# Edge passes of a graph network: TensorE runs step by step with fixed addresses, four selection buffers, ScalarE zeroes the banks, lane numbers in PSUM

### What is the reference?

```
x = x + GNN0(layernorm(x))      # three graph attention layers, 4 heads
x = x + FFN0(layernorm(x))      # mixture of experts
x = x + GNN1(layernorm(x))      # one weighted sum over the edges, then two matmuls
x = x + FFN1(layernorm(x))      # second mixture of experts

# one graph attention layer
h     = (x @ W).reshape(n, 4, 64)
e     = leaky_relu(al_s[src] + al_d[dst], 0.2)
alpha = exp(e - segment_max(e)[dst]) / segment_sum(...)
out   = segment_sum(alpha * h[src], dst)
# GNN1
neighbor = segment_sum(edge_weight * emb[src], dst)
```

### What was edited?

- TensorE goes step by step, and within a step tile by tile. The buffers and rows of a step have fixed addresses; only the bank's comes from a register. The matmuls of zeros at both ends of a tile are gone.
- The bounds of the tiles in each step come from a table `c.steps` which POOL has read before. TensorE loads eight registers at the start of each group; VectorE one per step (attention) or seven at the group's start (edge pass); ScalarE one per tile.
- There are four selection buffers: two for even and two for odd steps. VectorE weighs a step, then makes all comparisons of this step, then weighs the next. A register `clear_at` holds which `stepped` frees the buffer.
- ScalarE waits on `stepped` instead of `summed`, copies the bank, waits for that copy (`taken`), then writes zeros into the bank and signals `kept`. The first zeros of both banks come from VectorE.
- The lane numbers that the comparisons read are copied once per pass into PSUM (`lanes`); before, they were read from SBUF (`c.iota`). The other input, `c.drel`, stays in SBUF.

The core of the diff, of `attention_pass`; `edge_pass` is changed in the same way, with VectorE's loads at the group's start:

```diff
-        hot = [sb(f"hot{j}", [P, 2, P]) for j in range(2)]
+        hot = [[sb(f"hot{g}_{j}", [P, 2, P]) for j in range(2)] for g in range(2)]
-        zero = sb("zero", [1, AW], BF16)
+        zero = sb("zero", [P, AW])
+        lanes = ps("lanes", [P, 1, P])
...
-                def hots(q):
-                    for j in range(2):
-                        dve.wait_ge(stepped, q * 2 + (j + 1))
-                        v.tensor_tensor(hot[j][:, :, :],
-                                        c.iota[:, 0:P].rearrange("p (o n) -> p o n", o=1).to_broadcast([P, 2, P]),
+                def hots(step, tiles, side):
+                    with dve.Fori(*tiles) as n:
+                        q = n + step
+                        for j in range(2):
+                            dve.wait_ge(stepped, dve.snap(clear_at, min_val=0, max_val=NG * GP + NT) * 2 + (j + 1))
+                            v.tensor_tensor(hot[side][j][:, :, :],
+                                            lanes[:, :, :].to_broadcast([P, 2, P]),
...
+                        for l in range(GP):
                             if l:
                                 weigh(h, l)
-                            hots(m * GP + low + l)
-                        weigh(h, GP - 1)
-                        with dve.Fori(m * GP + (GP - 1) + low, m * GP + GP + high) as q:
-                            hots(q)
+                            begun.append(dve.value_load(c.steps[0:1, ds(m * GP + l)], min_val=0, max_val=NT - 1))
+                            dve.reg_mov(clear_at, begun[l - 1] + (m * GP + (l - 1)) if l > 1 else low + m * GP)
+                            hots(m * GP + l, (begun[l], begun[l + 1] + 1), l % 2)
...
-                        act.wait_ge(summed, u + 1)
+                        act.wait_ge(stepped, (m * GP + l1 + n) * 2 + 2)
+                        nc.scalar.activation(accs[:, ds(n), :].rearrange("p o d -> p (o d)"), bank, ACT.Copy
+                                             ).then_inc(taken, 1)
+                        act.wait_ge(taken, u + 1)
+                        nc.scalar.activation(bank, zero[:, :], ACT.Copy).then_inc(kept, 1)
...
-                        tiles = tiles_of(pe, m)
+                        begun = [pe.value_load(c.units[0:1, 0, ds(m)], min_val=0, max_val=NT - 1)]
+                        for l in range(GP):
+                            begun.append(pe.value_load(c.steps[0:1, ds(m * GP + l)], min_val=0, max_val=NT - 1))
...
+                        for l in range(GP):
+                            pe.wait_ge(weighed, m * GP + (l + 1))
+                            with pe.Fori(begun[l], begun[l + 1] + 1) as n:
+                                u = m + n
+                                pe.wait_ge(kept, u + 1)
                                 for j in range(2):
+                                    pe.wait_ge(hot_made, (m * GP + l + n) * 2 + (j + 1))
                                     for k in range(2):
+                                        ins = nc.tensor.matmul(A, hot[l % 2][j][:, k, :],
+                                                               rows[:, h * GB + l * W + j * 2 + k, :], start=False,
                                     ins.then_inc(stepped, 1)
-                            nc.tensor.matmul(A, zero[0:1, 0:P], zero[0:1, 0:AW], start=False, stop=True,
```

More of the change, by code:

```diff
@@ L992, in _ @@
                 ch.link(v.tensor_copy(node_carry[:, :], pnode))
+                for k in range(2):
+                    v.memset(acc[:, k, 0:AW], 0.0).then_inc(kept, 1)
                 for h in range(H):
@@ L1182, in _ @@
                         ins.then_inc(paid, 1)
[L1183 to L1197, removed]
+                        for l in range(GP):
+                            pe.wait_ge(weighed, m * GP + (l + 1))
+                            pe.sem_inc(passed[3], 1)
+                            with pe.Fori(begun[l], begun[l + 1] + 1) as n:
+                                u = m + n
+                                pe.wait_ge(kept, u + 1)
+                                A = acc[:, ds(u & 1), 0:AW].rearrange("p o d -> p (o d)")
@@ L1282, in weigh, with hots @@
                     v.tensor_tensor(r, r, w.to_broadcast([P, W, D]), ALU.mult).then_inc(weighed, 1)
[L1284 to L1291, removed]
+                def hots(step, tiles, side):
+                    with dve.Fori(*tiles) as n:
+                        q = n + step
+                        for j in range(2):
+                            dve.wait_ge(stepped, dve.snap(clear_at, min_val=0, max_val=NG * GP + NT) * 2 + (j + 1))
+                            v.tensor_tensor(hot[side][j][:, :, :],
+                                            lanes[:, :, :].to_broadcast([P, 2, P]),
+                                            c.drel[:, ds(q * W + j * 2, 2)].rearrange("p (k o) -> p k o", o=1)
+                                            .to_broadcast([P, 2, P]), ALU.is_equal).then_inc(hot_made, 1)
+                        dve.reg_mov(clear_at, q + 1)
+                clear_at = dve.alloc_register()
                 low_at = dve.alloc_register()
@@ L1347, in _ @@
                         m = i * 2 + h
-                        tiles = tiles_of(pe, m)
-                        with pe.Fori(*tiles) as n:
-                            u = m + n
-                            ends = pe.snap(ahead, min_val=0, max_val=GP * PACK + GP - 1)
-                            l0 = nc.s_assert_within(pe.snap(ends & (PACK - 1)), 0, GP - 1)
-                            l1 = nc.s_assert_within(pe.snap(ends >> 4), 1, GP)
-                            pe.wait_ge(kept, u + 1)
-                            A = acc[:, ds(u & 1), 0:D].rearrange("p o d -> p (o d)")
-                            nc.tensor.matmul(A, zero[0:1, 0:P], zero[0:1, 0:D], start=True, stop=False,
-                                             skip_group_check=True)
-                            pe.reg_load(ahead, c.units[0:1, 1, ds(u + 1)])
-                            with pe.Fori(l0, l1) as l:
-                                q = m * GP + l
-                                pe.wait_ge(weighed, q + 1)
-                                four = rows[:, ds(l * W + h * GB, W), :]
+                        begun = [pe.value_load(c.units[0:1, 0, ds(m)], min_val=0, max_val=NT - 1)]
@@ new lines, in _ @@
+                        for l in range(GP):
+                            begun.append(pe.value_load(c.steps[0:1, ds(m * GP + l)], min_val=0, max_val=NT - 1))
+                        for l in range(GP):
+                            pe.wait_ge(weighed, m * GP + (l + 1))
+                            pe.sem_inc(passed[3], 1)
+                            with pe.Fori(begun[l], begun[l + 1] + 1) as n:
+                                u = m + n
+                                pe.wait_ge(kept, u + 1)
+                                A = acc[:, ds(u & 1), 0:D].rearrange("p o d -> p (o d)")
@@ L1364, in _ @@
                                 for j in range(2):
-                                    pe.wait_ge(hot_made, (q + n) * 2 + (j + 1))
+                                    pe.wait_ge(hot_made, (m * GP + l + n) * 2 + (j + 1))
                                     for k in range(2):
-                                        ins = nc.tensor.matmul(A, hot[j][:, k, :], four[:, j * 2 + k, :], start=False,
+                                        ins = nc.tensor.matmul(A, hot[l % 2][j][:, k, :],
+                                                               rows[:, h * GB + l * W + j * 2 + k, :], start=False,
```

74 lines of the change are left out of this document (38 added, 36 removed).

### What did one profiled run look like?

One profiled execution on the slowest core, in us unless ns is written; L12 is line 12 of the kernel. 1 busy time (PEld: TensorE's weight loads), 2 busy tenths in 40 slices (PEclk: granted clock), 3 DMA queues, 4 the chain that ended last, 5 costly groups with the idle time before them and its releaser, 6 DMA issues. The chain is left out here.

```text
span 6823.0 us, 88590 instructions
## 1 busy us (share of the span) xinstructions
PE 4355.4 (64%) x17087; PEld 3163.3 (46%) x17088; DVE 3327.4 (49%) x7830; ACT 827.8 (12%) x2019; POOL 3535.6 (52%) x3600
## 2 busy tenths in 40 slices
PE   1456566645566763556663399999980556667679
PEld 0334444433344442334442188888870344445435
DVE  6366666655666674656667411011016344444645
ACT  0200000020000011000000133222220000001312
POOL 3577777477777747777771150000016777774000
PEclk6777778777778887777876699999995777789789
DMA  5433333343333334333332331111115333333011
GB/s 184 130 105 104 105 105 105 97 116 104 104 105 104 105 99 115 104 104 104 104 105 69 101 108 34 63 60 47 63 51 160 103 103 103 103 102 101 1 46 43
DMA packets 335554, 642.46 MB, mean 94 GB/s; under 512 B 72564, under 2 KB 215792, under 8 KB 333680
## 3 DMA queue, kind: packets, MB, share of 16 engines
q0 software_dynamic: 175472, 478.82, 25.2%
q1 hardware_dynamic: 150464, 155.39, 7.3%
q10 hardware_dynamic: 9552, 7.61, 0.4%
HBM read 544.09 MB, written 97.86 MB: 94 GB/s over the span
## 5 line engine op out<-in xcount | busy, mean ns | idle before, releaser
L941 POOL DMA_INDIRECT rows<-table,ix x2352 | 2304.4, 980 | 741.2 <-issue 684.8
L1201 PE MATMUL acc<-rows,hot 128*128 x5856 | 1628.1, 436 | 228.0 <-DVE hot L1048 175.9
L1201 PEld LDWEIGHTS acc<-rows,hot 128*128 128x128 f32 x5856 | 1168.2, 212 | 644.1 <-issue 433.4
L1048 DVE TENSOR_TENSOR hot<-iota,drel 128x256 f32<-128x256 f32 x1464 | 617.7, 428 | 571.3 <-PE acc L1201 566.9
L1246 POOL DMA_INDIRECT rows<-emb,ix x784 | 760.4, 970 | 261.0 <-issue 229.4
L1367 PE MATMUL acc<-rows,hot 128*128 x1952 | 581.4, 460 | 340.1 <-DVE hot L1288 323.8
L1042 DVE TENSOR_TENSOR rows<-rows,pw 128x1024 f32<-128x1024 f32 x588 | 712.5, 1212 | 0.0
L1367 PEld LDWEIGHTS acc<-rows,hot 128*128 128x128 f32 x1952 | 429.3, 232 | 475.5 <-issue 401.6
L1939 PE MATMUL p<-w,xT 128*128 128x256 f32 x2496 | 558.5, 382 | 22.0 <-ACT xT L1959 22.0
L1930 PE MATMUL p<-xt,w 128*128 128x256 f32 x2496 | 553.5, 380 | 9.7 <-DMA b<-in_b2all 9.7
L1939 PEld LDWEIGHTS p<-w,xT 128*128 128x128 f32 x2496 | 469.0, 190 | 97.8 <-issue 36.8
(11 more groups left out here) (394 smaller groups left out, 4252.9 us busy)
## 6 DMA issues: line engine op xcount, KB each, us to landing
rows<-table,ix POOLq DMA_INDIRECT x2352, 2.8
xg<-slots_in SPq DMA_DIRECT2D x79, 256.0 KB, 2.8
slots_out<-ys SPq DMA_DIRECT2D x78, 256.0 KB
table<-hs SPq DMA_DIRECT2D x147, 130.0 KB, 2.1
own_row<-table SPq DMA_DIRECT2D x21, 896.0 KB, 11.4
slots_in<-zsp SPq DMA_DIRECT2D x9, 1664.0 KB, 23.0
xin<-in_x POOLq DMA_DIRECT2D x14, 896.0 KB, 5.6
rows<-emb,ix POOLq DMA_INDIRECT x784, 2.7
```

Source lines behind the costliest of these rows:

```text
L941: pool.indirect_dma_start(rows[:, h * GB + k, 0:RW], None, table, bass.IndirectOffsetOnAxis(ap=ix[:, h, k:k + 1], axis=0)).then_inc(landed ...
L1048: v.tensor_tensor(hot[j][:, :, :], c.iota[:, 0:P].rearrange("p (o n) -> p o n", o=1).to_broadcast([P, 2, P]), c.drel[:, ds(q * W + j * 2, ...
L1201: ins = nc.tensor.matmul(A, hot[j][:, k, :], four[:, j * 2 + k, :], start=False, stop=False, skip_group_check=True)
```

### How long did it take before?

| | us |
|---|---|
| median of 3 runs | 6826.47 |
| profiled execution, its own time | 6824.6 |
| its span, first to last instruction | 6823.0 |
| PE busy | 4355.4 |
| DVE busy | 3327.4 |
| POOL busy | 3535.6 |
| ACT busy | 827.8 |
| mean granted TensorE clock, share of full speed | 0.808 |

### What did the forecast say?

POOL's gathers were taken to bound the passes. Gather savings of 41.9 and 17.4 us plus earlier pass ends of 14.4 and 1 sum to 74.7, from 6824.6 to 6750 us; range 6735 to 6790.

### Did it help?

The edit saved 0.9% of the run time.

The changed kernel takes 6766.49 us (median of 4 runs, 6759.31 to 6771.94), against 6827.92 for the kernel before (median of 4 runs beside them). The ratio is 0.991, with an interval of 0.9893 to 0.9927: 61 us less, where 75 were forecast.

A forecast was written before the change was run, and what follows sets the result against it.

The forecast's parts named there:

- POOL bounds the passes, and comparisons with two SBUF inputs hold its gathers: All passes run at POOL's pace; lane numbers in PSUM save 41.9 us in attention passes, 17.4 in the edge pass.
- The comparison costs nothing more: VectorE's comparison takes 0.42 us; a same-shape operation with a PSUM input takes 425 ns, so no added cost.
- Ten pairs in 22.5 us: TensorE's matmuls of a ten-pair group, first to last, take 22.5 us instead of 26.5; bounds 20.7 and 26.5.
- The stalls at a change of tile: New TensorE waits for VectorE, three per ten-pair group, 0.6 us each, 1.8 in all; the least sure term.
- The pass ends: Last matmul comes 41.5 us after an attention pass's last gather, not 46.3: 4.8 sooner, 14.4 for three passes.
- a late group: Ten-pair group near a pass's end: 14.0 us gap plus 22.5 of matmuls, 36.5 against POOL's 35.2, 1.3 late each.
- all is hidden: Rival: loads run under PE's last matmuls, no group is late, ends come 32.4 us after the last gather; 6723 us; chance 0.12.
- The edge pass's end: Same kind of tail as the attention passes' ends, half a group: 1 us sooner.
- ACT's second activation, VectorE's loads, the first zeros at nothing: ACT's extra 0.4 us per tile, DVE's loads under the `weigh`, and zeros under 1 us per pass all count as nothing.

The follow-up runs named there:

- e2: Kernel before, with only the lane numbers copied to PSUM and read there by the comparisons: 6773.53 us, ratio 0.9921 to the kernel before.
- e1: Changed kernel, with the comparisons reading the lane numbers from SBUF again: 6829.98 us, ratio 1.0007 to the kernel before.
- e5: Changed kernel, each two-lane comparison made as two one-lane comparisons with one tensor input, lane numbers in SBUF: 6778.86 us, ratio 0.9931 to the kernel before.
- e7: e3 with scaled old sums and marks of first edges also in PSUM: 6714.54 us, ratio 0.9837 to the kernel before.
- e3: Changed kernel, TensorE's attention-pass register loads moved to where it waits for others, seven per group instead of eight: 6728.59 us, ratio 0.9860 to the kernel before.

### Why was the prediction right, point by point?

**POOL bounds the passes, and comparisons with two SBUF inputs hold its gathers: shown.** The sum gave 59.3 us for it; the gathers' spans fell by 57.2. e2 has it alone, e1 takes it away, and e5 to e7 narrow the cause: what counts is a second tensor input in SBUF. The Trainium skill (SBUF — State Buffer, "Who interferes with whom") says that a VectorE instruction with two SBUF inputs contends with a GpSimd instruction that reads SBUF, and infers that a two-input `tensor_tensor` does not hold up the making of descriptors. These runs agree with the first statement: the gathers of 1.50 and 4.07 us read their row numbers `ix` from SBUF. They leave the inference open, since they don't show whether this read or the making of descriptors is held; the prediction's word that the gathers contradict it goes further than its rows.

The time fell into the forecast range by this part alone. The rest of the change, the larger part of the diff, was to bring 15 us and is worth some 7 in the times, which can't be told from nothing (e2 against the changed kernel). The range itself has a slip: by the prediction's own sum ten pairs in 21.5 us give 6726, not 6735.

**The comparison costs nothing more: right.** The line's mean is 417 ns with the lanes in PSUM, and was 428 before.

**Ten pairs in 22.5 us: right.** They take 22.3 in the last group shown above and 21.5 to 23.7 in the seven groups before it, with a mean of 22.8 in the three passes. The stalls at a change of tile are there, 0.4 to 0.65 us each against 0.6.

**The pass ends: the step that failed, by the size of a term.** The prediction put a late group at 14.0 + 22.5 = 36.5 us, 1.3 over POOL. In the three passes the gaps ahead of the last seven groups are 13.5 to 14.7, 14.2 in the mean, and the pairs take 22.8, together 37.0 against 35.2 on POOL: 1.8 late each. Two small errors, 0.2 in the gap and 0.3 in the pairs, are over a third of a difference of 1.3, and seven groups sum it. So the last group begins 24.2, 26.4 and 24.9 us after the last gather, not 21.0. And its own matmuls take 22.3 to 22.9, not 20.5: I had carried the gain of a late group (4.0) over to the last one, which had been faster than the others already, 24.5. That gave +4.5 us where -14.4 was forecast; the 19 us between are most of the miss.

What the new order gave, the loads took back: a late group was 10.7 + 26.2 = 36.9 us in e2 and is 37.0 here. e3 shows it: with the loads out of the way the pass ends fall from 46.5, 49.1 and 47.8 to 35.9, 36.4 and 36.2, and the time by 38 us. That is close to the rival "all is hidden", which the prediction had at 6723 with ends of 32.4; it needed another place for the loads.

**The edge pass's end: too small, by a step that the prediction left out.** Forecast 1 us, found 5.6. In this pass VectorE waits in each group for the second half of its gathers before it weighs the fourth step. The last group's matmuls behind this wait, on the timeline of the kernel before and then of the changed one:

```profile
6248.67 3.78 PE L1367 MATMUL acc<-rows,hot 128*128 x8 [8.04 <-DVE hot L1288]
...
6260.18 5.71 PE L1367 MATMUL acc<-rows,hot 128*128 x24 [0.75 <-DVE hot L1288]
```

```profile
6201.91 7.28 PE L1374 MATMUL acc<-rows,hot 128*128 128x256 f32 x24 [5.20 <-DVE hot L1296]
6209.64 3.81 PE L1374 MATMUL acc<-rows,hot 128*128 128x256 f32 x16 [0.45 <-DVE hot L1296]
```

They begin 5.2 and 5.3 us after the last gather's end, so nothing changed there. But 56 records, seven pairs, stood behind the wait before, and now 40, five pairs: the old loop made one pair's comparisons per step, three ahead of the wait, and the new one makes all of a step's, five. So this last stretch takes 11.5 us instead of 17.2. The other runs with the new loop end 16.9 to 18.2 us after the last gather, and e2, with the old one, 22.8 (22.4 before).

**ACT's second activation, VectorE's loads, the first zeros at nothing.** Not tried apart. POOL still waits for TensorE at most 0.3 us, and e3's ends miss the 35 us given for them by 0.9 to 1.4 us, so that little room is left for more; that these parts cost nothing is argued, not shown.

Open stay the 2 us between the attention passes: they appear in e2 as well (113.5 us against 111.5), which has only the lanes, and in e1 (114.3), which still makes the copy but does not read it; their cause is not known.

### What carries over to other kernels?

Where POOL issues indirect DMAs at its own pace, look for gathers that are longer than the median and at what VectorE runs beside them: an instruction with two tensor inputs in SBUF that runs when a gather begins holds it until the instruction ends, and here moving one input to PSUM took one copy per pass. A loop with fixed addresses pays for its bounds in register loads; put them where the engine waits for others, not between the last work of one group and the first of the next. And where a pass ends late by a small difference summed over groups, work out that difference to a tenth of a us, since each group adds it once more; and count what a loop has left to do behind the last wait for data, not only how fast it is.

### What did the runs show of the hardware?

- A VectorE instruction with two tensor inputs in SBUF that runs when a gather begins holds it until it ends: 0.22 us longer beside the comparison of the earlier trace rows, 3.1 beside a product of 3.42, and 0.55 beside two comparisons that follow one another. The gather ends 0.82 us after the instruction, in all 332 held by comparisons in the kernel before. A comparison that begins after the gather holds none (110 cases).
- Scans with two SBUF inputs hold gathers as well: 2.20 us beside the first of four scans that take 6.82 together.
- A register load of PE from SBUF takes 0.30 us, but eight stand 0.75 us apart, and the transpose behind them waits: 4.6 us without anything on PE.
- A comparison of one input against a number per partition takes 302 ns for 128 elements, one of two inputs 417 for 256. With two of the first in place of one of the second the kernel is 51 us faster than with both inputs in SBUF (e1) and 12 slower than with one in PSUM.
